# Graph attention kernel: a ring of four weight buffers at the end, a later global key, and an earlier split of the own-node weights

## What was changed

- In the last two tiles, from block 2 of the second to last on, the weights' high and low parts go round four buffers. Two are the old ones; the other two lie in the memory of the keys (`kt_hi`, `kt_lo`), which is free once all scores are done, so their first use waits for that.
- The global key's products and their use come one score block later in the first tile.
- The own-node weights' 256 main columns are split in the prologue, the high part on ScalarE and the low part on VectorE; only the two score columns are split after the global key.
- VectorE copies the transpose of Wlq between the two halves of the first low part of x, not after them.
- The first block of the first tile is transposed by TensorE before the score block of its slot, its low part is made before that slot's mask, and VectorE's transpose of the next masked x comes one slot later there.

```diff
@@ -30,6 +30,7 @@
 LAST_EXPS = (0, 1, 3, 7)
 LAST_TURNS = (1, 2)
 LAST_BLOCKS = (0, 1, 2, 3, 6, 7, 4, 5)
+RING, RING_FROM, RING_SHIFT = 4, 2, 80
 SPLIT_LAG = 5
 VALUE_LAG = 6
 LO_FIRST = (0, 6, 7)
@@ -109,6 +110,16 @@
     if is_first(i, par):
         return g + 1
     return EDGES[1] + 1 + sum(by_tensor_engine(i, par, k) for k in range(g))
+
+
+def in_tail(i, par, g):
+
+    return isinstance(i, int) and (2 * i + par, g) >= (TILES - 2, RING_FROM)
+
+
+def ring_place(i, par, g):
+
+    return ((2 * i + par - (TILES - 2)) * BLOCKS + g - RING_FROM) % RING
 
 
 def behind(i, par, j, lag):
@@ -213,6 +224,7 @@
         wk_copied = sem("wk_copied")
         warmed = sem("warmed")
         wg_loaded = sem("wg_loaded")
+        we_hi_ready = sem("we_hi_ready")
         x_loaded = [sem(f"x_loaded{k}") for k in range(2)]
         prep_pe = sem("prep_pe")
         prep_dve = sem("prep_dve")
@@ -301,6 +313,14 @@
             runs = squares(par)[:, piece].rearrange("p a (k q) -> p a k q", q=B)
             return runs[:, :, n * SUB:(n + 1) * SUB, :]
 
+        def weight_buffers(i, par, g):
+
+            place = ring_place(i, par, g) if in_tail(i, par, g) else g % 2
+            if place < 2:
+                return pt_hi[place][:], pt_lo[place][:]
+            cols = slice(RING_SHIFT + (place - 2) * KEYS, RING_SHIFT + (place - 1) * KEYS)
+            return kt_hi[:, 0, cols], kt_lo[:, 0, cols]
+
         def by_squares(flat):
             return flat.rearrange("p (k a q) -> p a k q", a=QUADS, q=B)
 
@@ -583,7 +603,7 @@
 
 
             def global_key(j):
-                if j == 1:
+                if j == 2:
                     pe.wait_ge(wg_loaded, 16 * 7)
                     pe.wait_ge(k_split, BLOCKS)
                     pe.wait_ge(prep_dve, DVE_MEAN)
@@ -627,6 +647,7 @@
                 pe.wait_ge(pt_ready, u + 1)
                 if g == 0:
                     at_least(pe, o_used, 2 * i + par)
+                hi, lo = weight_buffers(i, par, g)
                 joined = is_last(i, par) and g >= JOINED
                 opens = g == (JOINED if joined else 0)
                 closes = g == (JOINED if is_last(i, par) and not joined else BLOCKS) - 1
@@ -634,7 +655,7 @@
                     chunk = key_block(i, par, g) * SUB + k
                     w = slice(k * P, (k + 1) * P)
                     o = ps[:, J_BANK if joined else O_BANK + par, 0:D]
-                    last = three_passes(o, pt_hi[g % 2][:, w], pt_lo[g % 2][:, w], val[:, chunk, 0:D],
+                    last = three_passes(o, hi[:, w], lo[:, w], val[:, chunk, 0:D],
                                         val[:, chunk, D:2 * D], opens and k == 0, closes and k == SUB - 1)
                 last.then_inc(pv_done, 1)
 
@@ -650,11 +671,13 @@
                 last.then_inc(e_ready, 1)
 
             def slot(i, par, j):
+                ti, tpar, g = behind(i, par, j, SPLIT_LAG)
+                by_pe = exists(ti) and by_tensor_engine(ti, tpar, g)
+                if by_pe and is_first(ti, tpar) and g == 0:
+                    transpose_weights(ti, tpar, g)
                 if exists(i):
                     scores(i, par, j)
-                ti, tpar, g = behind(i, par, j, SPLIT_LAG)
-                by_pe = exists(ti) and by_tensor_engine(ti, tpar, g)
-                if by_pe and not (is_first(ti, tpar) and g > 0):
+                if by_pe and not is_first(ti, tpar):
                     transpose_weights(ti, tpar, g)
                 vi, vpar, vg = behind(i, par, j, VALUE_LAG)
                 if exists(vi):
@@ -706,6 +729,8 @@
             x_hi(1, 1)
             v_hi(0, 0)
             k_hi(0, 0)
+            act.wait_ge(wg_loaded, 16 * 7)
+            act.activation(we_hi[:, :, 0:D], raw["we"][:, :, 0:D], ACT.Copy).then_inc(we_hi_ready, 1)
             with act.Fori(0, BLOCKS // 2 - 1) as i:
                 x_hi(2 * i + 2, 0)
                 v_hi(2 * i + 1, 1)
@@ -736,8 +761,14 @@
                     act.wait_ge(t_ready, turned_so_far(i, par, g))
                 elif key_block(i, par, g) in EDGES:
                     act.wait_ge(moved[EDGES.index(key_block(i, par, g))], MOVES * (2 * i + par + 1))
-                at_least(act, pv_done, u - 1)
-                act.activation(by_squares(pt_hi[g % 2][:]), transposed(i, par, g, by_tensor_engine(i, par, g)),
+                first_round = BLOCKS * (TILES - 2) + RING_FROM + 2
+                if in_tail(i, par, g) and first_round <= u < first_round + 2:
+                    act.wait_ge(s_ready, BLOCKS * TILES)
+                elif in_tail(i, par, g) and u >= first_round + 2:
+                    act.wait_ge(pv_done, u + 1 - RING)
+                else:
+                    at_least(act, pv_done, u - 1)
+                act.activation(by_squares(weight_buffers(i, par, g)[0]), transposed(i, par, g, by_tensor_engine(i, par, g)),
                                ACT.Copy).then_inc(pt_hi_ready, 1)
 
             def slot(i, par, j):
@@ -836,10 +867,11 @@
                 dve.wait_ge(xs_hi_ready, cc + 1)
                 last = dve.tensor_tensor(xs_lo[0][:, cc, :], ps[:, cc, :], xs_hi[0][:, cc, :].bitcast(F32),
                                          ALU.subtract)
+                if cc == 0:
+                    dve.wait_ge(prep_pe, 1)
+                    step(dve.tensor_copy(wq_t[:], ps[:, M_BANK, :].rearrange(two, c=C)))
+                    at(DVE_WT)
             last.then_inc(xs_ready, 1)
-            dve.wait_ge(prep_pe, 1)
-            step(dve.tensor_copy(wq_t[:], ps[:, M_BANK, :].rearrange(two, c=C)))
-            at(DVE_WT)
             dve.wait_ge(wv_loaded, 16)
             step(dve.tensor_copy(wv_hi[:], raw["wlv"][:]))
             step(dve.tensor_tensor(wv_lo[:], raw["wlv"][:], wv_hi[:].bitcast(F32), ALU.subtract))
@@ -856,6 +888,9 @@
             v_add(0)
             v_lo(0)
             k_lo(0)
+            dve.wait_ge(we_hi_ready, 1)
+            step(dve.tensor_tensor(we_lo[:, :, 0:D], raw["we"][:, :, 0:D], we_hi[:, :, 0:D].bitcast(F32),
+                                   ALU.subtract))
             with dve.Fori(0, BLOCKS // 2 - 1) as i:
                 x_lo(2 * i + 2, 0)
                 v_add(2 * i + 1)
@@ -880,17 +915,17 @@
 
 
             def global_key(j):
-                if j == 2:
+                if j == 3:
                     dve.wait_ge(prep_pe, 5)
                     for cc in range(C):
                         rows = raw["wgq"][:, cc, :]
                         step(dve.tensor_tensor_reduce(rows, rows, ps[:, O_BANK, 0:D], SCALE, 0.0, ALU.mult,
                                                       ALU.add, raw["we"][:, cc, D:D + 1]))
                     step(dve.tensor_tensor(gv[:], ps[:, O_BANK + 1, 0:D], bgv_all[:], ALU.add))
-                if j == 4:
-                    step(dve.tensor_copy(we_hi[:], raw["we"][:]))
-                    step(dve.tensor_tensor(we_lo[:], raw["we"][:], we_hi[:].bitcast(F32),
-                                           ALU.subtract))
+                    cols = slice(D, D + 2)
+                    step(dve.tensor_copy(we_hi[:, :, cols], raw["we"][:, :, cols]))
+                    step(dve.tensor_tensor(we_lo[:, :, cols], raw["we"][:, :, cols],
+                                           we_hi[:, :, cols].bitcast(F32), ALU.subtract))
                     at(PREP_DVE)
 
 
@@ -940,8 +975,9 @@
             def weights_lo(i, par, g):
                 u = 2 * BLOCKS * i + BLOCKS * par + g
                 dve.wait_ge(pt_hi_ready, u + 1)
-                dve.tensor_tensor(by_squares(pt_lo[g % 2][:]), transposed(i, par, g, by_tensor_engine(i, par, g)),
-                                  by_squares(pt_hi[g % 2][:].bitcast(F32)),
+                hi, lo = weight_buffers(i, par, g)
+                dve.tensor_tensor(by_squares(lo), transposed(i, par, g, by_tensor_engine(i, par, g)),
+                                  by_squares(hi.bitcast(F32)),
                                   ALU.subtract).then_inc(pt_ready, 1)
 
             def add_values(i, par):
@@ -1033,7 +1069,7 @@
                 last = exists(pi) and is_last(pi, ppar)
                 if exists(pi) and not last and not starting and j < PIECES:
                     turn_squares(pi, ppar, j)
-                if j in LO_FIRST:
+                if j in LO_FIRST or (starting and j == SPLIT_LAG):
                     if exists(gi):
                         weights_lo(gi, gpar, g)
                     if exists(i) and j == BLOCKS - 1:
@@ -1070,7 +1106,7 @@
                     return
                 if j == 4 and exists(ni):
                     moments(ni, npar)
-                if j == 4 and exists(i) and par == 1 and exists(i + 1):
+                if j == (SPLIT_LAG if starting else 4) and exists(i) and par == 1 and exists(i + 1):
                     turn_masked_x(i + 1)
                 if j == 5:
                     if exists(i) and par == 1 and exists(i + 1):
@@ -1104,8 +1140,8 @@
 DVE_WT = 1
 DVE_WV = 3
 DVE_A = 7
-DVE_MEAN = 10
-PREP_DVE = 15
+DVE_MEAN = 11
+PREP_DVE = 16
```

## The program it belongs to

```python
x_bar = jnp.mean(x, axis=0, keepdims=True)
lQ = masked_x @ Wlq
lK = x @ Wlk
lV = x @ Wlv + blv
gQ = masked_x @ Wgq
gK = x_bar @ Wgk
gV = x_bar @ Wgv + bgv
es = masked_x @ Wes
eV = masked_x @ Wev + bev
local_scores = lQ @ lK.T * scale
local_scores = jnp.where(adj_matrix, local_scores, jnp.float32(-1000000000.0))
global_scores = gQ @ gK.T * scale
max_score = jnp.maximum(jnp.max(local_scores, axis=1, keepdims=True), jnp.maximum(global_scores, es))
le = jnp.exp(local_scores - max_score)
ge = jnp.exp(global_scores - max_score)
ee = jnp.exp(es - max_score)
denom = jnp.sum(le, axis=-1, keepdims=True) + ge + ee
res = le / denom @ lV + ge / denom * gV + ee / denom * eV
x_recon = jnp.maximum(res, masked_x)
# result: _layernorm(x + x_recon)
```

## Baseline

| | |
|---|---|
| time, median of 3 runs (lowest, highest) | 809.13 us (808.17, 809.39) |
| the profiled execution's own time | 808.54 us |
| its span in the profile | 806.7 us |
| TensorE matmul busy | 795.6 us (99%) |
| VectorE busy | 645.6 us (80%) |
| ScalarE busy | 339.1 us (42%) |
| GpSimd busy | 251.7 us (31%) |
| granted TensorE clock, mean | 0.999 |
| share of TensorE in the chain that ended last | 96% |

### One profiled run, no edit

The page is one execution under the profiler, slowest core; times in us unless marked ns, Lnnn a source line. Parts: engine busy times, 40 slices in busy tenths (PEclk is TensorE's granted clock), DMA queues, the critical chain, the costliest instruction groups (busy, mean ns, idle before and its releaser), DMA issues.

```text
span 806.7 us, 16991 instructions
## 1 busy us (share of the span) xinstructions
PE 795.6 (99%) x5214; PEld 719.2 (89%) x5214; DVE 645.6 (80%) x1382; ACT 339.1 (42%) x594; POOL 251.7 (31%) x295
## 2 busy tenths in 40 slices
PE   8999999999999999999999999999999999999997
PEld 7987899999999999999999999989999999999986
DVE  4777877888888878888887878888887878888876
ACT  3442533344444443444444333444444433444442
POOL 0004133333232333333322333333323333332321
PEclk9999999999999999999999999999999999999999
DMA  8302687887879798787878798787878898787863
GB/s 230 97 31 53 187 251 226 247 246 215 234 207 247 203 255 251 220 239 207 238 213 236 215 260 238 226 237 212 227 226 222 233 250 241 223 232 220 245 171 86
DMA packets 153686, 171.37 MB, mean 212 GB/s; under 512 B 46913, under 2 KB 129473, under 8 KB 153665
## 3 DMA queue, kind: packets, MB, share of 16 engines
q1 hardware_dynamic: 153664, 171.11, 75.9%
HBM read 101.32 MB, written 69.73 MB: 212 GB/s over the span
## 4 chain that ended last, share of the span: by engine, by line
PE 96%; DVE 2%; issue 1%; ACT 0%; POOL 0%; POOLq 0%; DVEq 0%
PE ps L504 32%; PE ps L505 31%; PE ps L506 31%; PE ps L526 1%; DVE turned L936 1%; PE ps L518 0%; DVE score L905 0%; PE ps L620 0%; PE ps L563 0%; PE ps L593 0%; ACT score L729 0%; DVE pt_lo L943 0%; DVE xs_lo L837 0%; ACT xs_hi L689 0%; DVE wq_t L841 0%
## 5 line engine op out<-in xcount | busy, mean ns | idle before, releaser
L444 POOL TENSOR_SCALAR score<-adj_in 128x1024 f32<-128x1024 uint8 x128 | 135.2, 1056 | 508.0 <-DVE pt_lo L943 400.9
L740 ACT ACTIVATE pt_hi<-score 128x512 fp32r<-128x512 f32 x250 | 157.7, 631 | 322.0 <-PE ps L506 313.8
L504 PE MATMUL ps<-val,pt_hi 128*128 128x256 f32 x1024 | 285.5, 279 | 1.1 <-DVE pt_lo L943 0.8
L505 PE MATMUL ps<-val,pt_hi 128*128 128x256 f32 x1024 | 282.9, 276 | 0.0
L506 PE MATMUL ps<-val,pt_lo 128*128 128x256 f32 x1024 | 282.9, 276 | 0.0
L905 DVE CUSTOM_DVE_ANT_0 score<-ps,score 128x512 f32<-128x512 f32 x256 | 173.8, 680 | 84.5 <-PE ps L506 82.4
L504 PEld LDWEIGHTS ps<-val,pt_hi 128*128 128x128 f32 x1024 | 192.3, 188 | 13.5 <-DVE pt_lo L943 3.1
L505 PEld LDWEIGHTS ps<-val,pt_hi 128*128 128x128 f32 x1024 | 192.3, 188 | 11.4
L506 PE MATMUL ps<-kt_hi,mt_lo 128*128 128x512 f32 x512 | 202.4, 395 | 0.0
L505 PE MATMUL ps<-kt_lo,mt_hi 128*128 128x512 f32 x512 | 202.4, 395 | 0.0
L504 PE MATMUL ps<-kt_hi,mt_hi 128*128 128x512 f32 x512 | 201.6, 394 | 0.0
(11 more groups left out here) (98 smaller groups left out, 577.6 us busy)
## 6 DMA issues: line engine op xcount, KB each, us to landing
spare<-turned SPq DMA_DIRECT2D x125, 512.0 KB, 4.3
score<-spare SPq DMA_DIRECT2D x500, 128.0 KB, 3.8
adj_in<-in_adj_dram SPq DMA_DIRECT2D x64, 256.0 KB, 3.5
x_in<-in_x_dram SPq DMA_DIRECT2D x8, 512.0 KB, 4.0
m_in<-in_L_gnn_masked_x_dram SPq DMA_DIRECT2D x64, 64.0 KB, 2.9
fin_in<-in_L_gnn_masked_x_dram SPq DMA_DIRECT2D x32, 128.0 KB, 2.1
fin_in<-in_x_dram SPq DMA_DIRECT2D x32, 128.0 KB, 4.5
out_dram<-y SPq DMA_DIRECT2D x32, 128.0 KB, 3.5
```

The source lines that it names most:

```text
L444: gp.tensor_scalar(score[par][:, cols], adj_in[:, cols], -1.0, MASKED, ALU.add, ALU.mult).then_inc(bias_ready, 1)
L504: pe.matmul(o, w_hi, m_hi, start=start, stop=False, skip_group_check=True)
L505: pe.matmul(o, w_hi, m_lo, start=False, stop=False, skip_group_check=True)
L740: act.activation(by_squares(pt_hi[g % 2][:]), transposed(i, par, g, by_tensor_engine(i, par, g)), ACT.Copy).then_inc(pt_hi_ready, 1)
```

## Expected

TensorE, busy 795.6 of 806.7 us, sets the time, so only its waits can be won back. The gains 0.4 + 1.5 + 0.7 + 0.5 = 3.1 us off 809.13 give 806.0 us, between 804.7 and 807.6.

## Timing with the edit

The kernel needs nearly the same time, 0.29% less.

| | before | after |
|---|---|---|
| median of 15 runs (lowest, highest) | 809.02 us (807.89, 810.63) | 806.52 us (805.21, 809.72) |
| ratio, 95% interval | | 0.9971 (0.9959 to 0.9983) |
| the profiled execution's own time | 808.54 us | 806.58 us |
| its span in the profile | 806.7 us | 804.8 us |

The change makes the kernel 0.29% faster, about 2.5 us. Ten of the 15 executions after took 805.21 to 806.58 us at a mean granted clock of 0.998 or 0.999, the other five 807.97 to 809.72 us at 0.995 to 0.997, and none of these five was traced. TensorE's busy time is the same (795.5 us, where it had 795.6), VectorE's is 1.2 us less (644.4, before 645.6); what changed is where TensorE waits. The kernel after has 20 to 35 more source lines, so the three passes of a product are L524 to L526 where they were L504 to L506.

What follows compares the result with a forecast made beforehand.

Steps and rivals of the forecast that it cites:

- The hole before the global key's products: First tile: a 1.4 us score block fills the 1.6 us idle before the key's products, moving later work forward; gain 1.5 us.
- The wait of the first weigh block for the low part of its weights: First weigh block: its 0.7 us wait for pt_lo goes, by earlier transpose and low part; gain 0.7 us.
- The earlier copy of Wlq's transpose: Product of the two weight matrices: it waits 1.1 us for this copy, but also needs ScalarE's copy; gain 0.4 us.
- The ring of four buffers: Last blocks: the ring removes waits where buffers are the limit, in three late blocks; gain 0.5 us in all.
- The wrong step: Prologue: the added 0.6 us on ScalarE and 0.7 us on VectorE fit into slack.
- time off VectorE ahead of the self products: First tile: splitting the own-node weights in the prologue takes about 2 us off VectorE before the self products.
- The strongest way to slower: Prologue: loads landing some 5 us later hold up ScalarE's x copies and TensorE, for 811 us; slower had chance 0.02.

## Afterwards

### Why the prediction was right, and one of its steps wrong

The prediction named 806.0 us as the sum of four gains, 0.4 + 1.5 + 0.7 + 0.5, with nothing lost elsewhere. The kernel took 806.52 us, 2.5 us less than the 809.02 of before, a ratio of 0.9971 (0.9959 to 0.9983), which leaves room for a gain of 1.4 to 3.3 us.

The main cause is that TensorE, which sets the time, stood still twice in the first two tiles, once ahead of the global key's products and once ahead of the first weigh block, and no longer does. With only the later global key and the new order of the first weights put into the kernel before, it took 806.00 us against 808.51, a ratio of 0.9969 (0.9957 to 0.9981), as much as the whole change. With these two undone and everything else kept it took 808.20 against 808.77, a ratio of 0.9994 (0.9984 to 1.0004). The stretch from the first score matmul to the self products of tile 1 tells the same: 28.42 us before, 26.04 after.

- The hole before the global key's products, forecast as 1.5 us with the move of what follows it: right. The idle time fell from 1.6 to 0.2 us, and with the key put back the stretch was 1.41 us longer. A score block, which needs nothing that is still under way, stands in the hole.
- The wait of the first weigh block for the low part of its weights, forecast as 0.7 us: right in kind, too small. With the old order put back the stretch was 0.96 us longer. The forecast took the idle time in the trace of before, 0.69 us. Matmuls overlap, so the starts tell more: that matmul started 1.09 us behind the last score matmul (86.92 to 88.01), where 0.23 is the usual distance, and the one behind it 0.23 us later, where 0.12 is usual. Together that is 0.97 us more than usual.
- The earlier copy of Wlq's transpose, forecast as 0.4 us: 0.30 in the two traces (from the transpose of Wlk to the product of the weight matrices 1.43 us, before 1.73). The product now waits for ScalarE's copy, as foreseen. Where the load of Wlk came early, from its transpose to the first value product took 3.66 us in two kernels with the earlier copy and 4.07 in the one without, 0.41 us as forecast.
- The ring of four buffers, forecast as 0.5 us: right. The tail is 25.06 us, and 25.56 with two buffers to the end; over all kernels run it gives 0.3 to 0.5 us. Only the blocks whose split waited for a buffer gained; those that wait for a TensorE transpose kept their gaps.
- The wrong step: that the split of the own-node weights, 0.6 us on ScalarE and 0.7 us on VectorE, fits into the slack of the prologue, so that it costs nothing. It cost 0.46 us. The prediction looked for slack at the wrong place, at the loads that ScalarE waits for. These were there in time: ScalarE's part of the split started at 19.50 us, right behind its copy of the keys. What had no slack was VectorE's chain: low part of x, sum of values, ScalarE's high part, low part of values, low part of keys, and the next keys' products wait for the last of them. The split and the wait behind it took 0.92 us at the head of that chain, which had less than that to spare: before the change, the low part of the keys was done at 26.71 us and the next keys' products started at 27.37. With the split taken out of the prologue that round of the loop fell from 6.84 us to the 6.40 of before. In two kernels whose other rounds were slower, 6.50 us, it added only 0.20 to that round. What it was credited with, time off VectorE ahead of the self products, was not needed: with the whole split made there the stretch up to tile 1 stayed at 26.05 us.

By the traces the terms are 0.3 + 1.4 + 1.0 + 0.5 - 0.46 = 2.7 us, against 2.5 measured. The forecast's sum was 3.1; most of the difference of 0.6 is the 0.46 that it put at nothing. The two spans differ by only 1.9 us, since in the trace after the load of Wlk landed later, though the same loads were issued ahead of it: TensorE's transpose of it started at 8.12 us and not at 7.36. In the six other kernels run, with the same loads, it started at 6.01, 6.05, 6.08, 7.12, 7.97 and 8.00 us, so this is the scatter of single executions. The strongest way to slower, loads that land 5 us late, did not come about.

### What to carry to other kernels

When one engine is busy 99% of the span, list its few waits and fill each with work that needs nothing still under way; these gains add up one by one (1.41 + 0.96 us against 2.38 together). Before an operation is moved into a stretch because the engine is only 75% busy there (VectorE, 15.0 of the 20 us from 40 to 60 us in the kernel before), follow the chain of dependent steps that it would stand ahead of, up to the wait of the bounding engine: 0.9 us at its head cost TensorE half a microsecond, although VectorE had a quarter of its time free. And check that what the move relieves was on the path at all.

### What the runs showed of the hardware

The start of the kernel varies by itself. The load of Wlk, 256 KB, took 5.5 us to land in the kernel before, 6.3 in the kernel after and 4.0 in the one with two buffers to the end, with the same issues ahead of it, and in the five kernels with the earlier copy that ran at full clock the first value product starts anywhere from 9.67 to 11.17 us. A single span can't size a change of half a microsecond; stretches between marks behind the start can: from the first score matmul to the self products of tile 1 it was 26.04 or 26.05 us in each of the four kernels with both parts of the first tiles.

In one trace, that of the kernel with the first tiles' parts undone, TensorE's granted clock fell. The rows give the stretch, busy time of TensorE, weight loads, VectorE, ScalarE and GpSimd, then the granted clock, DMA share and GB/s:

```profile
8.00:9.40 1.40, 0.63 (x4) 0.41 (x5) 1.37 (x3) 0.60 (x1) 0.00 (x0) 1.00 1.00 336
...
10.00:13.50 3.50, 3.50 (x13) 2.94 (x12) 2.00 (x5) 0.00 (x0) 0.00 (x0) 0.51 0.82 232
13.50:14.00 0.50, 0.50 (x6) 0.50 (x6) 0.02 (x1) 0.00 (x0) 0.00 (x0) 1.00 1.05 334
```

It was at 1.2 GHz (0.51 of full) for about 3.5 us and back at 2.4 GHz behind; ahead of the fall TensorE had waited 0.9 us for Wlk and 0.8 us for ScalarE's copy. The Trainium skill, "TensorE: Matmul & The Clock Gate", section "What's actually happening", states that the clock has just these two rates; the rows agree. The first score matmul came at 64.22 us, in the kernel with only the key back, where the transpose of Wlk started alike (8.00 us, here 7.97), at 62.20. Of these 2.0 us the fall made 1.7: at the third block's x transpose, 19.35 and 17.66 us, the delay was 1.69. The rest comes from loop rounds of 6.50 us, not 6.41, which another kernel had without any fall. That execution took 810.89 us, where the median of the same kernel is 808.20. The kernel after had the same two waits (0.8 and 0.8 us) and no fall, so such waits do not always bring one on. Whether falls are what sets the five executions after the change at a mean clock of 0.995 to 0.997 apart, and whether the change makes such executions more frequent, is open: in 23 executions of the kernel before beside the experiments the mean was 0.997 to 1.000.

The split of the own-node weights took VectorE much longer in the kernel before than at the other places where it was made:

```profile
71.54 1.03 DVE L891 CAST we_hi<-raw_we 128x516 fp32r<-128x516 f32 x1
72.60 1.41 DVE L892 TENSOR_TENSOR we_lo<-raw_we,we_hi 128x516 fp32r<-128x516 f32 x1
```

Made right behind the key's use, the same two took 0.43 (from 69.64 us) and 0.69 us (from 70.10). In the kernel before, GpSimd was at work on masks from 71.25 us on; in the other it was idle from 69.32 to 70.61. The cast of the two score columns alone shows it more sharply. With only the key put back it took 0.65 us and ended at 71.28, GpSimd's masks at 71.25; after the change it took 0.17 us, with GpSimd idle from 71.39 to 72.28:

```profile
70.63 0.65 DVE L926 CAST we_hi<-raw_we 128x4 fp32r<-128x4 f32 x1
66.83 4.42 POOL L464 TENSOR_SCALAR score<-adj_in 128x1024 f32<-128x1024 uint8 x4 [65.31 <-DVE kt_lo L863]
...
71.38 0.17 DVE L926 CAST we_hi<-raw_we 128x4 fp32r<-128x4 f32 x1
66.97 4.42 POOL L464 TENSOR_SCALAR score<-adj_in 128x1024 f32<-128x1024 uint8 x4 [65.45 <-DVE kt_lo L863]
```

The Trainium skill, "SBUF — State Buffer", section "Who interferes with whom", states that VectorE and GpSimd share a pair of SBUF ports as an exclusive lock: a cast of VectorE's in a two-port mode that comes second waits for the whole of GpSimd's instruction, and an instruction with two SBUF inputs contends with one of GpSimd's that reads SBUF. The traces agree with this, in that the small cast ended right behind GpSimd's masks, and again in the kernel with both parts of the first tiles undone (73.31 and 73.29 us); no run here moved GpSimd alone. It was no part of the gain: with both parts of the first tiles undone the long cast and subtraction were gone from the first tile, and the stretch up to tile 1's self products was 28.40 us, where the kernel before had 28.42.
